# Routed feed-forward: probabilities turned one pair later, and the null product over 128 zero-padded rows

**Profile.** The page is one execution under the profiler, slowest core; times in us unless marked ns, Lnnn a source line. Parts: engine busy times, 40 slices in busy tenths (PEclk is TensorE's granted clock), DMA queues, the critical chain, the costliest instruction groups (busy, mean ns, idle before and its releaser), DMA issues.

```text
span 830.0 us, 13258 instructions
## 1 busy us (share of the span) xinstructions
PE 660.6 (80%) x4646; PEld 485.0 (58%) x4646; DVE 466.8 (56%) x1417; ACT 444.5 (54%) x839; POOL 324.2 (39%) x387
## 2 busy tenths in 40 slices
PE   6879788549999998139789579999928856999990
PEld 4657577222222224036579569999826756999990
DVE  7885748951111114886665825555755783555572
ACT  5476332569999996536631634434507264444450
POOL 1183232302233221247130456775532045677553
PEclk9799999759999999559999669999958977999995
DMA  9200000458200000000000276666530027666654
GB/s 332 81 0 1 1 1 2 141 182 290 101 1 2 1 2 1 1 0 1 1 1 7 53 282 203 196 203 199 163 108 0 1 53 253 224 194 209 202 163 159
DMA packets 35541, 83.27 MB, mean 100 GB/s; under 512 B 5008, under 2 KB 19728, under 8 KB 34960
## 3 DMA queue, kind: packets, MB, share of 16 engines
q1 hardware_dynamic: 30352, 71.81, 26.3%
q0 software_dynamic: 5120, 10.58, 4.7%
HBM read 65.56 MB, written 16.81 MB: 99 GB/s over the span
## 4 chain that ended last, share of the span: by engine, by line
PE 56%; DVE 19%; ACT 10%; issue 7%; DMA 4%; POOL 3%; SPq 0%; DVEq 0%; ACTq 0%; POOLq 0%
PE ps L1925 18%; PE ps L1936 8%; PE ps L1837 7%; PE ps L1627 4%; PE ps L1732 4%; ACT arena L1408 3%; PE ps L1820 3%; ACT arena L1317 2%; DVE arena L704 2%; DVE arena L702 2%; PE ps L1691 1%; DVE stats L609 1%; POOL arena L502 1%; DMA arena<-xs,wqk 1%; PE ps L1912 1%
## 5 line engine op out<-in xcount | busy, mean ns | idle before, releaser
L1925 PE MATMUL ps<-arena 128*128 128x256 f32 (+1 forms) x768 | 154.0, 352 | 2.3 <-issue 1.2
L1463 ACT ACTIVATE arena<-ps,arena 128x256 f32<-128x256 f32 (+1 forms) x192 | 84.1, 438 | 126.4 <-issue 76.5
L1925 PEld LDWEIGHTS ps<-arena 128*128 128x128 f32 x768 | 128.4, 195 | 17.8 <-issue 3.5
L1408 ACT ACTIVATE arena<-ps 128x1024 f32<-128x1024 f32 (+2 forms) x160 | 135.8, 957 | 3.8 <-PE ps L1820 2.5
L941 DVE SCALAR_TENSOR_TENSOR arena<-ps,arena 128x256 f32<-128x256 f32 (+1 forms) x192 | 84.4, 440 | 81.2 <-ACT arena L1463 79.2
L582 POOL DMA_INDIRECT yd<-arena,wqk x80 | 78.6, 983 | 67.5 <-DVE arena L963 56.5
L546 POOL DMA_INDIRECT arena<-xs,wqk x80 | 77.6, 970 | 31.4 <-issue 15.2
L1837 PE MATMUL ps<-arena 128*32 128x512 f32 (+3 forms) x768 | 83.2, 505 | 2.7 <-DVE arena L1174 1.6
L534 POOL TENSOR_SCALAR_AFFINE_SELECT arena<-arena 128x512 f32<-128x512 f32 x64 | 40.6, 634 | 111.7 <-ACT arena L1408 111.7
L1936 PE MATMUL ps<-arena 128*128 128x128 f32 x640 | 79.5, 275 | 2.0 <-DVE arena L963 2.0
L1936 PEld LDWEIGHTS ps<-arena 128*128 128x128 f32 x640 | 75.2, 192 | 2.5 <-issue 2.4
(11 more groups left out here) (294 smaller groups left out, 1215.9 us busy)
## 6 DMA issues: line engine op xcount, KB each, us to landing
arena<-in_wall SPq DMA_DIRECT2D x48, 836.0 KB, 4.6
arena<-scr_q SPq DMA_DIRECT2D x8, 512.0 KB, 6.9
arena<-scr_k SPq DMA_DIRECT2D x8, 512.0 KB, 7.8
arena<-yd SPq DMA_DIRECT2D x8, 512.0 KB, 5.5
xs<-Xn SPq DMA_DIRECT2D x8, 260.0 KB, 4.8
scr_q<-arena SPq DMA_DIRECT2D x4, 384.0 KB, 4.6
scr_k<-arena SPq DMA_DIRECT2D x4, 384.0 KB, 4.4
arena<-xs,wqk POOLq DMA_INDIRECT x80, 3.4
```

Of the source, the lines that this page charges most:

```text
L1408: nc.scalar.activation(dst, src, ACT.Exp, scale=AD ** -0.5).then_inc(sem("exp", i), 1)
L1463: nc.scalar.activation(sl[:, k % 3, 0:rows], ps[:, k % 3, 0:rows], ACT.Silu, bias=raw[:, slot, EW_BA + f:EW_BA + f + 1]).then_inc(sem("sil ...
L1925: ins = mm(ps[:, bank, 0:rows], raw[:, slot, w + P * f:w + P * (f + 1)], xTt[:, j % 2, 0:rows], start=True, stop=True)
```

**Timings so far.**

| | us |
|---|---|
| Median of 3 runs | 832.02 (829.0, 832.02, 835.29) |
| The profiled execution's own time | 831.72 |
| Its span, first to last instruction | 830.0 |
| PE (matmul) busy | 660.6, 80% |
| VectorE busy | 466.8, 56% |
| ScalarE busy | 444.5, 54% |
| GpSimd busy | 324.2, 39% |
| TensorE clock granted, mean over the span | 0.889 |

**Reference program.**

```python
def routed(x, w_qr, w_kvr, w_q, w_kv, w_out, null_kv, null_token):
    NQ, NK, H, DH = (128, 64, 8, 64)             # g = 4 groups, b = 2 sequences
    q_top, q_idx = top_k(einsum('bnd,gd->bgn', x, w_qr), NQ)
    kv_top, kv_idx = top_k(einsum('bnd,gd->bgn', x, w_kvr), NK)
    q = einsum('bgnd,ged->bgne', x[q_idx], w_q)
    k, v = split(einsum('bgnd,ged->bgne', x[kv_idx], w_kv), 2)
    v = v * sigmoid(kv_top)
    k = concatenate([null_kv[0], k])             # one null key per head
    v = concatenate([null_kv[1], v])             # one null value per head
    attn = softmax(q @ k.T * DH ** -0.5)         # 128 queries x 65 keys, 8 heads
    o = (attn @ v) @ w_out.T * sigmoid(q_top)
    return where(counts > 0, scatter_add(o, q_idx) / counts, null_token)
```

**Change tried.** In the matrix engine's loop, `trans` comes one iteration later, behind the scores of one more pair, and `outp` with it; the last iterations are written out. On VectorE, `evac_out` comes one iteration later and ahead of `norm`. The product of the null probabilities takes all 128 rows of `PTn` and `nullvo`. The rows from 8 on are set to zero by GpSimd: `nullvo` once at the start of the program, `PTn` in each routed block. ScalarE has two new waits that order its writes behind these.

```diff
             def ffn(i):
-                if i:
+                if i == 0:
+                    nc.gpsimd.memset(nullvo[:, :, :], 0.0).then_inc(sem("warm"), 1)
+                else:
                     pool.wait_ge(*x_of(i, NC - 1))
...
+                nc.gpsimd.memset(PTn, 0.0)
                 pool.wait_ge(sem("folded"), 2 * G + 1)
...
-                for n in range(1, NB + 3):
+                for n in range(1, NB + 4):
                     if n < NB:
                         softmax(n)
+                    if n >= 4:
+                        evac_out(n - 4)
                     if n <= NB:
                         norm(n - 1)
-                    if n >= 3:
-                        evac_out(n - 3)
...
                     act.wait_ge(sem("nullp"), 2)
+                    act.wait_ge(sem("warm"), 3)
...
                 def evac_PT(n):
+                    if n == 0:
+                        act.wait_ge(*at("nullk", i, B))
...
-                    mm(ps[:, 6 + n % 2, 0:D], PTn[0:FH, n % 2, :], nullvo[0:FH, g, :], start=False, stop=True
+                    mm(ps[:, 6 + n % 2, 0:D], PTn[:, n % 2, :], nullvo[:, g, :], start=False, stop=True
                        ).then_inc(sem("outp", i), 1)
 
-                for n in range(NB + 1):
+                for n in range(NB):
                     if n + 2 < NB:
                         scores(n + 2)
-                    if n < NB:
-                        trans(n)
                     if n:
-                        outp(n - 1)
+                        trans(n - 1)
+                    if n >= 2:
+                        outp(n - 2)
+                outp(NB - 2)
+                trans(NB - 1)
+                outp(NB - 1)
```

**Effect.** New time over old: 0.9866, so faster.

The changed kernel takes 820.7 us, the median of 4 runs (819.1 to 822.4), against 832.0 before (4 runs, 829.0 to 835.3): a ratio of 0.9866, 95% interval 0.9829 to 0.9903. The forecast was 820. The profiled execution took 819.84 us with a span of 818.1.

What follows compares the result with a forecast made beforehand. A ring of waits through TensorE, VectorE and GpSimd was taken to bound the pair loops, 3.43 us per pair falling to 2.55. Savings of 6.8 + 4.8 = 11.6 us gave 820.4 against the median, taken as 820; range 815 to 826.5.

Steps and rivals of the forecast that it cites:

- The ring, 3.43 us per pair: Pair loops before: TensorE, VectorE and GpSimd wait for each other in turn; 6.86 us per turn of two pairs.
- The cost of a pair, 2.55: Mid-loop after the change: TensorE's own work per pair, 2.55 us, or 2.93 without the padding; VectorE 2.47.
- No other ring: New order: three cross-waits checked, all said to be shorter than 2.55 us per pair, so TensorE's work bounds mid-loop.
- The first loop, instant by instant: First pair loop: scores(3) runs in idle time, one pair ahead; scatter at 113.5 instead of 120.3, 6.8 us saved.
- The second loop: Second pair loop: scatter at 433.8 instead of 438.64, 4.8 us saved; less to give, its tail already at full clock.
- the stretch at half clock behind the first wait: Second loop's start: half clock taken as still there, lasting 0.4 us longer into outp(0), moving the scatter from 433.4 to 433.8.
- The memsets and the waits: GpSimd's zeroing and ScalarE's new waits: cost nothing, hidden in idle time; without cover some 1.5 us in all.
- That the gap stays: Rival 1, around the null product: 0.38 us not due to eight rows, pair costs 2.93, time 826; chance 0.08.
- The rule on weight loads: Null product: a load's time goes by columns, not rows; by that alone padding changes nothing, giving rival 1's time, 826.
- That the reorder gives nothing: Rival 2, both pair loops: only the padding gains, about 2 us per loop, time 828; chance 0.04.
- the rival of a falling clock: Rival 3, both loops: TensorE at half clock needs 5.1 us per pair, time 846 or so; chance 0.03.
- something is given back behind: Rival 4, later stages: starting earlier, they meet other half-clock stretches, 3 to 4 us either way, unfavourable 824; chance 0.10.

Runs made afterwards that it cites:

- the run with eight rows first or third: The change, but with the eight-row null product first of the five products in the first block, third in the second; 830.1 us, one execution.
- the kernel with both orders: The change, with trans(7) ahead of outp(6) at the end and norm ahead of evac_out with a late wait; 818.2 us, ratio 0.9825.

**Why the prediction was right.**

**The ring, 3.43 us per pair.** Right. The run with the padding alone turned it in 6.47 where 6.48 was worked out, which tests how many pairs a turn holds as well as its length.

**The cost of a pair, 2.55.** Right: 2.54 in the change, 2.93 with eight rows, as worked out. VectorE, which was put right beneath at 2.47, shows its own step where it has no wait: 2.46 in the second loop (412.73 to 415.19, line 796).

```profile
412.73 0.65 DVE L796 TENSOR_REDUCE arena<-ps 128x8 f32<-128x520 f32 x1
...
415.19 0.65 DVE L796 TENSOR_REDUCE arena<-ps 128x8 f32<-128x520 f32 x1
```

There TensorE starts behind, after its wait at the loop's beginning, and VectorE works through the scores at its own rate; TensorE's transposes still come 2.54 apart. The two limits are within 0.08 us.

**No other ring.** Right for the change, but the list was not complete. The one that closes when VectorE keeps its old order, 5.85 us for two pairs, was not in it; it did not matter because the change moves `evac_out` too. In the new order a turn of this ring through the maximum spans three pairs. The prediction gave VectorE's edit no worth of its own, and it carries over a quarter of the first loop's gain: 2.2 of 7.6 us (33.33 to 25.75, the change at full clock).

**The first loop, instant by instant.** The loop started 1.25 us late; with that taken off, trans(6) is at 107.4 (107.3 forecast), trans(7) at 110.25 (110.1), outp(7) at 111.8 (111.6) and the scatter at 113.6 (113.5). The gain was 6.68, forecast 6.8. That scores(3) fills the idle time and the loop runs one pair ahead shows at 91.38, where scores(3) now runs. Not all of the 6.68 is the order's and the padding's. Before, this loop fell to half clock a second time, at its end (0.50 from 112.7 to 115.9): trans(6) at 112.74 to trans(7) at 116.28 took 3.54 us, against 2.01 at full clock in the second loop. The changed kernel has no such stretch. The forecast had taken the end at full clock without saying why; by these two distances that is an estimated 1.5 us.

**The second loop.** Mis-sized: 5.62 us, forecast 4.8. The term that failed is the stretch at half clock behind the first wait, which I took over from before and which did not come; the windows view has 1.00 for this loop. The prediction had allowed up to 1 us for it. So the total of 820 against 820.7 is in part luck: the loops gave 12.3 us and not 11.6, and a later start of the first loop (1.25 us) and a shorter rest (1.03 us), which no term of the sum holds, came on top.

**The memsets and the waits.** Nothing, as said: no row of the loops is idle on their account. Ahead of the loops GpSimd's row behind the first memset starts at 15.16 us, against 15.21 before. That the memsets need not delay the first loop shows in the run with eight rows first or third, which has them and reaches scores(1) at 87.13, 0.16 us behind the kernel before. That they never do is not shown, since there is one profile without them.

**The rivals.** That the gap stays is refuted by the products over 96 and 128 rows, which have none. The rule on weight loads that the prediction cited beside this rival holds for the loads themselves: two take as long with eight rows (0.29 us, line 1717 of before) as with 128 (0.30, line 1723 of the change). What was drawn from it, that the padding changes nothing, fails: the gaps ahead of and behind the small product cost 0.38. The price of this rival, 5.5 us, was somewhat high; eight rows cost the two loops 2.26 each, 4.5 together. That the reorder gives nothing is refuted by the run of the order alone, whose loops are 5.3 and 3.4 us shorter than before, partly because they ran at full clock throughout; in the middle of the loop, at full clock in both, the step is 2.93 against 3.43. The clock did not fall: 0.94 and 1.00 against 0.91 and 0.95. (The price of the rival of a falling clock was summed short: 40.8 against 33.3 and 31.0 is 17.3 us, so some 849 and not 846.) That something is given back behind is a matter of the single execution: what follows the second scatter took 391.36 us before and 390.33 in the first profile of the change, but 392.5 in its second, and 388.3 to 394.9 over all the profiles. So the 3 to 4 us either way that were allowed for it are about what single executions differ by, and the median of the change shows no such loss.

**What to carry to other kernels.**

When several engines are each half idle in a software pipeline, write down the rings: which instruction stands behind which on its own engine, and how many items one turn moves on. Moving a waiting step one item later on one engine is often not enough; the engine that evacuates its result may close a second ring, so move both and check each. A product over a few rows between full ones can cost more than one padded with zeros: here 8 and 64 rows cost 0.38 us more each time, 96 and 128 did not. It pays where the operands can be padded off the path.

**What the runs showed of the hardware that was not expected.**

Profiled executions reached scores(1) of the first loop anywhere between 86.97 and 92.12 us, with the code ahead of it all but the same. The clock has the main part in this. The 32 passes of the null keys, two columns wide, take 6.98 or 6.99 us in the four profiles that reach the loop last (90.47 to 92.12), and 3.87 to 4.41 in the other eight (86.97 to 89.49). Each timeline has its row, the first of the changed kernel:

```profile
32.78 4.22 PE L1602 MATMUL ps<-nullk,arena 128*128 128x2 f32 x32
```

and the same products in the kernel with both orders:

```profile
33.98 6.99 PE L1604 MATMUL ps<-nullk,arena 128*128 128x2 f32 x32
```

The windows view of just these passes, in the same order, has a granted clock of 0.86 and 0.50:

```profile
32.78:37.00 4.22, 4.22 (x35) 4.22 (x33) 2.95 (x14) 1.02 (x1) 0.00 (x0) 0.86 0.02 4
```

```profile
33.98:40.97 6.99, 6.99 (x35) 6.99 (x34) 2.46 (x12) 1.02 (x1) 0.00 (x0) 0.50 0.01 2
```

The 1.25 us by which the first profile of the change came late lie just ahead of these passes: the 32 passes before them start at 29.33 us and the null keys at 32.78, at a clock of 0.55 (line 1581), where before it was 29.18 and 31.18, at 1.00 (line 1575). Why the clock falls in one execution there and not in another is not shown.

Such a start moved the time of a profiled execution by up to 5 us, where 12 were under test. In the profiled execution of the order alone it is 3.5 us, and the code outside the loops took another 2.5 us more than before; so it came out 4 us above the expectation although its loops were no longer than expected. That the median of ten owes its 4 us to the same is not shown, as only one of them was profiled. Where an edit sits in a short stretch, the length of that stretch in the profile tells more than the whole time of ten runs.
